# Squeeze-and-expand gate: the second x tile of each chunk loaded with D on the partitions, its transposes on TensorE left out

**Profiler page.** One profiled execution on the slowest core, in us unless ns is written; L12 is line 12 of the kernel. 1 busy time (PEld: TensorE's weight loads), 2 busy tenths in 40 slices (PEclk: granted clock), 3 DMA queues, 4 the chain that ended last, 5 costly groups with the idle time before them and its releaser, 6 DMA issues.

```text
span 758.3 us, 16508 instructions
## 1 busy us (share of the span) xinstructions
PE 720.9 (95%) x6404; PEld 711.7 (94%) x6404; DVE 528.1 (70%) x744; ACT 451.4 (60%) x678; POOL 443.1 (58%) x330
## 2 busy tenths in 40 slices
PE   2999799999999999999989999999999999999992
PEld 1999799999999999999989999999999999999992
DVE  3569867485567787878657857647556778787872
ACT  1455346456777657666665554645577765756662
POOL 2767588787898251515047878878789726161100
PEclk9999999999999999999999999999999999999996
DMA  9899919859436498988999998986943659898487
GB/s 320 248 304 299 316 63 306 299 197 329 143 112 166 151 341 312 329 312 279 390 385 324 319 388 272 315 274 213 336 118 112 168 174 347 301 342 309 167 334 304
DMA packets 153622, 203.16 MB, mean 268 GB/s; under 512 B 4496, under 2 KB 137168, under 8 KB 137168
## 3 DMA queue, kind: packets, MB, share of 16 engines
q1 hardware_dynamic: 144096, 134.95, 56.1%
q10 hardware_dynamic: 9456, 67.21, 22.4%
HBM read 135.04 MB, written 67.11 MB: 267 GB/s over the span
## 4 chain that ended last, share of the span: by engine, by line
PE 85%; DVE 6%; SPq 2%; issue 2%; DMA 2%; ACT 0%; POOL 0%
PE bank L377 29%; PE bank L363 26%; PE bank L336 13%; PE bank L319 13%; PE bank L346 4%; DVE raw L605 2%; DVE h L596 2%; DMA slot<-r_x 1%; SPq L231 1%; DMA raw<-L_rec_W 1%; DVE t2p L709 1%; SPq L198 1%; ACT spread L481 0%; DVE spread L682 0%; SPq L214 0%
## 5 line engine op out<-in xcount | busy, mean ns | idle before, releaser
L363 PE MATMUL bank<-turned,wt 128*128 128x128 f32 x2048 | 273.4, 277 | 3.5 <-DVE h L596 2.7
L363 PEld LDWEIGHTS bank<-turned,wt 128*128 128x128 f32 x2048 | 251.0, 193 | 4.7 <-issue 3.0
L283 POOL COPY packed<-slot 128x512 f32<-128x512 f32 x171 | 211.8, 1247 | 67.9 <-PE bank L319 48.7
L468 ACT ACTIVATE wt<-bank 128x512 f32<-128x512 f32 x256 | 152.0, 597 | 163.5 <-PE bank L336 158.5
L377 PE MATMUL bank<-wt,h 128*128 128x128 f32 x2048 | 246.0, 275 | 0.0
L377 PEld LDWEIGHTS bank<-wt,h 128*128 128x128 f32 x2048 | 236.9, 192 | 1.4
L596 DVE TENSOR_TENSOR h<-bank,h 128x512 f32<-128x512 f32 x192 | 131.5, 689 | 108.0 <-PE bank L363 108.0
L463 ACT ACTIVATE turned<-bank 128x512 f32<-128x512 f32 x256 | 152.1, 594 | 75.7 <-PE bank L319 75.6
L641 DVE TENSOR_TENSOR slot<-bank,spread 128x512 f32<-128x512 f32 x224 | 154.7, 691 | 51.8 <-PE bank L377 49.8
L274 POOL TENSOR_TENSOR raw<-raw,s2t 128x1024 f32<-128x1024 f32 x48 | 91.3, 1913 | 88.5 <-DMA raw<-L_rec_W 88.5
L336 PE MATMUL bank<-ident,raw 128*128 128x128 f32 x896 | 136.6, 276 | 5.6 <-DVE raw L605 4.4
(11 more groups left out here) (54 smaller groups left out, 198.7 us busy)
## 6 DMA issues: line engine op xcount, KB each, us to landing
slot<-r_x SPq DMA_DIRECT2D x64, 1024.0 KB, 8.3
raw<-L_rec_W SPq DMA_DIRECT2D x112, 512.0 KB, 7.0
out<-slot ACTq DMA_DIRECT2D x56, 1024.0 KB, 7.9
out<-spread ACTq DMA_DIRECT2D x8, 1024.0 KB, 8.8
turned<-L_rec_W SPq DMA_DIRECT2D x8, 512.0 KB, 7.2
packed<-L_rec_W SPq DMA_DIRECT2D x8, 512.0 KB, 8.0
spread<-L_rec_b SPq DMA_DIRECT2D x4, 32.0 KB, 5.6
spread<-L_rec_g SPq DMA_DIRECT2D x4, 32.0 KB, 5.4
```

The costliest lines, as they stand in the source:

```text
L283: nc.gpsimd.tensor_copy(packed_of(half, j, t, g)[:, :, :], x_tile(half, t)[:, :, g * GC:(g + 1) * GC].rearrange("p d c -> p c d")).then_in ...
L363: mm = nc.tensor.matmul(mm_bank[g % MM_BANKS][:, c * P:(c + 1) * P], wt_c[:, g * GC + c, :], turned[g % 2][:, c, :], start=True, stop=True)
L468: nc.scalar.activation(wt[:, g * BANK:(g + 1) * BANK], banks[g % len(banks)][:, :], ACT.Copy).then_inc(prep_copied, 1)
```

**Starting point.**

- time, median of 3: 757.17 us (757.07 to 761.91)
- the profiled execution's own time: 760.07 us
- its span in the trace: 758.3 us
- PE busy: 720.9 us (95%), 6404 instructions
- PE weight loads busy: 711.7 us (94%)
- DVE busy: 528.1 us (70%)
- ACT busy: 451.4 us (60%)
- GpSimd (POOL) busy: 443.1 us (58%)
- DMA moved: 203.16 MB in 153622 packets, mean 268 GB/s
- DMA queue of the loads (q1), share of 16 engines: 56.1%, 144096 packets, 134.95 MB
- DMA queue of the stores (q10), share of 16 engines: 22.4%, 9456 packets, 67.21 MB

**Task.**

```python
B, DIM, C = 256, 512, 64;  INTER = 128;  EPS = 1e-5
h = einsum('bdc,cid->bci', x, W1) + b1
h = relu((h - m1) * (g1 * rsqrt(v1 + EPS)) + be1)
y = einsum('bci,cdi->bcd', h, W2) + b2
y = (y - m2) * (g2 * rsqrt(v2 + EPS)) + be2
w = sigmoid(transpose(y, (0, 2, 1)))      # float32, [B, DIM, C], as x
```

**Change tried.** The second tile of every chunk in both halves is loaded with d on the partitions: for each d and each b one run of 64 channels, 256 bytes, where before a partition took one run of 8 KB for each quarter of the tile. GpSimd packs it as before, and TensorE uses the packed piece as the moving operand of the product, without the transpose and without ScalarE's copy. A packed buffer that holds such a group comes free when the product has read it. The waits that counted transposes are counted anew, and the loads into `packed` and `turned` for layer 2 both wait for the last product of the squeeze phase. The ScalarE loop over the middle chunks is unrolled.

```diff
+    DIRECT = [(half, j) for half in range(2) for j in range(4)]
...
+        def is_direct(half, j, t):
+            return t == LAST_T and (half, j) in DIRECT
+        tiles = [(half, j, t) for half in range(HALVES) for j in range(CHUNKS) for t in range(TILES)]
+        turned_tiles = [tile for tile in tiles if not is_direct(*tile)]
+        def packs(half, j, t, g):
+            return GROUPS * tiles.index((half, j, t)) + g + 1
         def turns(half, j, t, g):
-            return (TILES * GROUPS) * j + (N_PHASE * half + t * GROUPS + g + 1)
+            return GROUPS * turned_tiles.index((half, j, t)) + g + 1
...
-                sp.dma_start(x_tile(half, t)[:, p * n:(p + 1) * n, :],
-                             x[row:row + P, bass.ds(j * P + p * n, n), :]).then_inc(x_loaded[t], 16)
+                if is_direct(half, j, t):
+                    rows = x[row + p * n:row + (p + 1) * n, j * P:(j + 1) * P, :].rearrange("b d c -> d b c")
+                else:
+                    rows = x[row:row + P, j * P + p * n:j * P + (p + 1) * n, :]
+                sp.dma_start(x_tile(half, t)[:, p * n:(p + 1) * n, :], rows).then_inc(x_loaded[t], 16)
...
-                        sp.wait_ge(turn_made, turns(half, LAST_J, LAST_T, LAST_G))
+                        sp.wait_ge(group_made, products(half, 0, LAST_J, LAST_T, LAST_G))
...
-                if turns(half, j, t, g) > PACKED:
-                    pool.wait_ge(turn_made, turns(half, j, t, g) - PACKED)
+                before = packs(half, j, t, g) - 1 - PACKED
+                if before >= 0:
+                    tile = tiles[before // GROUPS]
+                    if is_direct(*tile):
+                        half_before, j_before, t_before = tile
+                        pool.wait_ge(group_made, products(half_before, 0, j_before, t_before, before % GROUPS))
+                    else:
+                        pool.wait_ge(turn_made, turns(*tile, before % GROUPS))
...
             def squeeze_tile(half, j, t, turn_next, between):
                 for g in range(GROUPS):
-                    if g < LAST_G:
+                    direct = is_direct(half, j, t)
+                    if g == LAST_G:
+                        turn_next()
+                    elif not direct:
                         turn(half, j, t, g + 1)
+                    if direct:
+                        pe.wait_ge(x_packed, packs(half, j, t, g))
                     else:
-                        turn_next()
-                    pe.wait_ge(turn_copied, turns(half, j, t, g))
+                        pe.wait_ge(turn_copied, turns(half, j, t, g))
+                    moving = packed_of(half, j, t, g) if direct else turned[g % 2]
...
                         mm = nc.tensor.matmul(mm_bank[g % MM_BANKS][:, c * P:(c + 1) * P],
-                                              wt_c[:, g * GC + c, :], turned[g % 2][:, c, :],
+                                              wt_c[:, g * GC + c, :], moving[:, c, :],
                                               start=True, stop=True)
...
-                with act.Fori(1, LAST_J) as j:
+                for j in range(1, LAST_J):
                     turned_chunk(j, nothing)
```

More of the change, by code:

```diff
@@ L143, in products @@
             return (TILES * GROUPS) * j + (N_PHASE * (2 * half + phase) + t * GROUPS + g + 1)
+        def is_direct(half, j, t):
[4 more added lines that the diff above has]
+            return GROUPS * tiles.index((half, j, t)) + g + 1
         def turns(half, j, t, g):
-            return (TILES * GROUPS) * j + (N_PHASE * half + t * GROUPS + g + 1)
+            return GROUPS * turned_tiles.index((half, j, t)) + g + 1
         def packed_of(half, j, t, g):
-            return packed[(turns(half, j, t, g) - 1) % PACKED]
+            return packed[(packs(half, j, t, g) - 1) % PACKED]
         def items(half, phase, j, g):
@@ L240, in _ @@
                         load_lot(half, 0, j + 1, q)
-                    sp.wait_ge(x_packed, turns(half, j, 0, LAST_G))
+                    sp.wait_ge(x_packed, packs(half, j, 0, LAST_G))
                     for p in range(PIECES):
@@ L244, in _ @@
                         load_lot(half, 0, j + 1, RAW + p)
-                    sp.wait_ge(x_packed, turns(half, j, LAST_T, LAST_G))
+                    sp.wait_ge(x_packed, packs(half, j, LAST_T, LAST_G))
                     for p in range(PIECES):
@@ L314, in turn @@
             def turn(half, j, t, g):
-                pe.wait_ge(x_packed, turns(half, j, t, g))
+                pe.wait_ge(x_packed, packs(half, j, t, g))
                 for c in range(GC):
@@ L353, in squeeze_tile @@
                 for g in range(GROUPS):
-                    if g < LAST_G:
+                    direct = is_direct(half, j, t)
+                    if g == LAST_G:
+                        turn_next()
+                    elif not direct:
                         turn(half, j, t, g + 1)
-                    else:
-                        turn_next()
-                    pe.wait_ge(turn_copied, turns(half, j, t, g))
+                    if direct:
+                        pe.wait_ge(x_packed, packs(half, j, t, g))
+                    else:
+                        pe.wait_ge(turn_copied, turns(half, j, t, g))
+                    moving = packed_of(half, j, t, g) if direct else turned[g % 2]
                     if t == 0:
@@ L394, in _, with turn_second @@
             for half in range(HALVES):
+                def turn_second(j):
+                    if not is_direct(half, j, LAST_T):
+                        turn(half, j, LAST_T, 0)
                 def squeeze_chunk(j, rest_of_first):
-                    squeeze_tile(half, j, 0, lambda: turn(half, j, LAST_T, 0), rest_of_first)
+                    squeeze_tile(half, j, 0, lambda: turn_second(j), rest_of_first)
                     squeeze_tile(half, j, LAST_T, lambda: turn(half, j + 1, 0, 0),
@@ L416, in _ @@
                     tr.then_inc(bn_turned, 1)
-                squeeze_tile(half, LAST_J, 0, lambda: turn(half, LAST_J, LAST_T, 0), nothing)
+                squeeze_tile(half, LAST_J, 0, lambda: turn_second(LAST_J), nothing)
                 def first_of_phase2(g):
@@ L481, in sigmoid, with copy_second @@
                 nc.scalar.activation(part, part, ACT.Sigmoid).then_inc(sigm_done, 1)
+            def copy_second(half, j):
+                if not is_direct(half, j, LAST_T):
+                    copy_turned(half, j, LAST_T, 0)
             def turned_tile(half, j, t, turned_next, between):
                 for g in range(GROUPS):
-                    if g < LAST_G:
+                    if g == LAST_G:
+                        turned_next()
+                    elif not is_direct(half, j, t):
                         copy_turned(half, j, t, g + 1)
-                    else:
-                        turned_next()
                     between(g)
@@ L527, in turned_chunk @@
                 def turned_chunk(j, rest_of_first, first=False):
-                    turned_tile(half, j, 0, lambda: copy_turned(half, j, LAST_T, 0), rest_of_first)
+                    turned_tile(half, j, 0, lambda: copy_second(half, j), rest_of_first)
                     def next_of_phase1(g):
@@ L559, in first_of_phase2 @@
                     relus(LAST_T, g)
-                turned_tile(half, LAST_J, 0, lambda: copy_turned(half, LAST_J, LAST_T, 0), lambda g: relus(0, g))
+                turned_tile(half, LAST_J, 0, lambda: copy_second(half, LAST_J), lambda g: relus(0, g))
                 turned_tile(half, LAST_J, LAST_T, nothing, first_of_phase2)
@@ L628, in output_tile @@
                 if type(k) is int and k == 0:
-                    dve.wait_ge(turn_made, turns(half, LAST_J, t, LAST_G))
+                    dve.wait_ge(x_packed, packs(half, LAST_J, t, LAST_G))
                 elif type(k) is int and k == LAST_J and t == LAST_T:
```

**Forecast.** TensorE was taken to bound the squeeze phase, then the second tile's load cycle, 44 to 46 us instead of 49.5. Half 0 gains about 9 us, half 1 about 10 less some 7, together 12: 745 us, range 726 to 796.

**Effect.** The edit cost 2.6% of the run time.

| | before | after |
|---|---|---|
| time, median | 757.75 us (4 runs, 757.07 to 761.91) | 778.88 us (4 runs, 775.37 to 781.67) |
| ratio to before, 95% interval | | 1.0265 (1.0207 to 1.0322) |
| span of the profiled execution | 758.3 us | 777.9 us |
| PE busy, instructions | 720.9 us, 6404 | 689.0 us, 5892 |
| ACT busy | 451.4 us | 386.5 us |

The account below looks back on a forecast made before the run.

Parts of the forecast that it names:

- The cost of a run of 256 bytes: Loads of the direct second tiles: 19 to 28 us estimated for each tile of 16,384 runs, 20.5 us taken.
- Its worse case: Direct tile loads: a 256-byte run costs as much as one of 512 bytes, 28 ns, so a tile takes 28 us.
- The price at the start of half 0: First chunk of half 0: the longer first load costs 10 us, in a stretch with the DMA at 95% or more.
- three gains of 3.5 us: Half 0, three chunks: each gains 3.5 us from the shorter cycle.
- the few us by which TensorE was late anyway: Start of half 0: TensorE was already late by a few us, counted as a gain against the longer first load.
- what the queue had idle: Start of half 0: idle time of the DMA queue, unsized, counted in to reach about 9 us gained.
- The start of half 1: Half 1: its first direct tile loads behind the outputs, costing some 7 us of a gain of about 10.
- The gain of a steady chunk: Steady squeeze chunk: TensorE needs 42.4 us, the second tile's single-buffer cycle 44 to 46 us, instead of 49.5.
- How many chunks gain: Squeeze phase: three chunks in each half gain, at most 7 us each, 42 us in all.
- The last chunk: Last chunk of a half: 16 copies and 8 scalings fill GpSimd for 31.5 us; TensorE would merely wait, no gain.
- The strongest way to the other side: Direct tiles take 28 us, DMA bounds six cycles, 4 us each, plus 9 at each start: near 798 us; slower 0.37.

**Why the prediction was wrong.**

It forecast 745 us, faster; the kernel takes 778.88 us, slower by 2.65%. That is inside the range that it gave, 726 to 796 us, but on the other side of the kernel before. The main cause is the second tile of the first chunk of each half. Its load in runs of 256 bytes stands in a stretch where the kernel waits for the DMA: at the start of half 0 the stage became 18.7 us longer, and in the first two chunks of half 1 11.9 us, of which not all is the load's. With only these two tiles loaded directly, in the new way, the kernel took 792.08 us (ratio 1.045); with only the other six it took 751.93 us (ratio 0.990), a gain.

Added up by stages, the prediction set 29 us of gains against prices of 17 us. The traces show 11.0 us of gains and 30.6 us of losses.

**The cost of a run of 256 bytes: right.** The prediction took 20.5 us for a tile, near a line through the times of a packet of 8 KB and of 512 bytes. The trace shows about 220 GB/s, 19.1 us, against 10 us for the old runs, and 18.6 ns for a run where the line gives 19. Its worse case, a floor of 28 ns a run, is not what the chip does. The Trainium skill, page "DMA: Bandwidth & Descriptors", section "Why small descriptors are slow (HBM only)", tells of a fixed overhead of about three cycles for each packet beside 256/32 of payload. By that rule 512 bytes lose less than 256, and the trace agrees in direction: 419, 290 and 220 GB/s for 8 KB, 512 and 256 bytes.

**The price at the start of half 0: the term that failed most.** The prediction charged 10 us, the extra DMA time of one tile, and set against it three gains of 3.5 us, the few us by which TensorE was late anyway and what the queue had idle, and came to 9 us won in half 0. Its terms don't give that: 10.5 less 10 is 0.5, and from 16 to 76 us TensorE was idle 3.1 us and the queue about 3 (share 0.95), so that even with both in full it would be 6.6. The stage grew by 18.7 us, and by 18.1 with the short runs and all the old transposes, so the load alone is enough for this price. It is more than the bytes and runs ask for: from 25 to 61 us the DMA share was 0.74, where before it was 1.01. SyncE's timeline after:

```profile
24.77 0.80 SPq L215 DMA_DIRECT2D slot<-r_x  x1
25.61 5.67 SPq L247 DMA_DIRECT2D spread<-L_rec_b  x1
31.33 0.59 SPq L247 DMA_DIRECT2D spread<-L_rec_g  x1
...
50.90 0.58 SPq L230 DMA_DIRECT2D raw<-L_rec_W  x1
51.69 0.74 SPq L215 DMA_DIRECT2D slot<-r_x  x1
52.47 6.35 SPq L247 DMA_DIRECT2D spread<-L_rec_b  x1
```

The same place before:

```profile
24.51 0.58 SPq L198 DMA_DIRECT2D slot<-r_x  x1
25.13 0.65 SPq L231 DMA_DIRECT2D spread<-L_rec_b  x1
...
38.96 0.58 SPq L214 DMA_DIRECT2D raw<-L_rec_W  x1
39.59 0.58 SPq L198 DMA_DIRECT2D slot<-r_x  x1
```

SyncE issues five small parameter loads behind each quarter of the tile. Behind a direct quarter the first of them took 4.2 to 6.4 us to issue (0.57 to 0.65 us behind an old one), and the others 0.59 us each, so the last lot of W1 of that chunk, which stands behind the third quarter, was issued at 50.9 us instead of 39.0. TensorE waited 6.44 and 3.78 us for the last lots, and GpSimd 9.86 us for the tile, where before it had waited 4.78:

```profile
47.52 1.12 PE L359 MATMUL bank<-ident,raw 128*128 128x128 f32 x4 [6.44 <-DVE raw L641]
56.41 0.66 PE L359 MATMUL bank<-ident,raw 128*128 128x128 f32 x4 [3.78 <-DVE raw L641]
60.49 1.09 POOL L306 COPY packed<-slot 128x512 f32<-128x512 f32 x1 [9.86 <-DMA slot<-r_x]
```

With the small loads moved to ScalarE's queue in both kernels, the first chunk was 11.0 us longer with the change instead of 18.7, 2 us more than the bare 9 us of the longer load. But that move also let both kernels start 11 us later, and without the small loads it was the weight lots behind direct quarters that took 4.18 and 6.82 us to issue. So the split of the 18.7 us into runs and queue order stays open. The lower clock during and after these waits (0.86 in the mean from 25 to 61 us) has a part too, which may be small: from 25 to 61 us an instruction of TensorE took 0.131 us (25.19 for 192), before 0.115 (34.09 for 296); for 192 instructions that makes 3 us, an estimate. No run measures it by itself.

**The start of half 1: foreseen at 7 us, chunks 0 and 1 lost 11.9.** The prediction saw the first direct tile load behind the outputs. That is what chunk 0 shows, 6.1 us longer: GpSimd waited 9.85 us for the tile, TensorE 4.91 us for its first packed piece. With the transposes left out and the old loads, chunk 0 was 0.4 us shorter. The prediction did not see that the queue stays behind for another chunk: before, the DMA share was already 0.93 from 420 to 480 us, after it 1.02. In chunk 1, 5.8 us longer, TensorE waited 8.07 us for one W1 lot, and the granted clock of the stretch averaged 0.89. This second part is not the short runs' alone: with the old loads and the transposes left out, chunk 1 was 5.1 us longer too, with a wait of 7.90 us; with the short runs and the old transposes it was 4.7 us longer. How the two share it is not shown. TensorE's timeline with the change:

```profile
433.46 2.08 PE L391 MATMUL bank<-packed,wt 128*128 128x128 f32 x8 [4.91 <-POOL packed L306]
466.40 1.12 PE L359 MATMUL bank<-ident,raw 128*128 128x128 f32 x4 [8.07 <-DVE raw L641]
```

**The gain of a steady chunk: right in size, for another reason.** The prediction put 42.4 us on a steady chunk for TensorE and 44 to 46 for the tile's single buffer and load, of 49.5. The steady chunk did take 46.7 us, 3.1 less, but mostly for another reason, so that the nearness is luck. With the transposes left out and the loads as before it took 45.9 us, and GpSimd waited for no load of the tile. What the load adds is then 0.8 us; with it GpSimd waited 2.05 us for the tile. The rest is VectorE beside GpSimd: VectorE works without a pause, and its scaling of a weight lot (1.22 us alone) takes 1.94 us beside GpSimd's copies, so that two groups take it 3.06 us, in which TensorE needs 2.65. GpSimd, whose copies grow from 1.08 to about 2.1 us beside the scaling, has no pause there either, and no run tells which of the two sets the pace. The Trainium skill, page "SBUF — State Buffer", section "🔬 SBUF: two separate sides", says that a VectorE operation with two SBUF inputs and a GpSimd operation that reads SBUF lock each other out of a shared pair of ports. The trace agrees: the scaling reads two operands of SBUF and grows to 1.94 us, the addition from PSUM, with one, stays at 0.64 to 0.69 us.

**How many chunks gain: three in each half were counted, it was about one.** Only chunk 2 of each half won much, 3.1 and 2.6 us; chunk 1 of half 0 won 1.0 us and chunk 1 of half 1 lost. Chunk 0 of half 0 could hardly win: with the transposes left out and the old loads it ended 4.2 us later than before, not earlier. VectorE also works through layer 2's parameters there (busy 13.8 of the 14 us from 61 to 75, before as well as with the transposes alone left out), which fits, but no run took that work away. With the old loads chunks 1 and 2 of half 0 and chunk 2 of half 1 won 3.7 to 3.9 us each. So the forecast of three times 3.5 us for each half had its size for chunk 2.

**The last chunk: right for GpSimd, a few us missed.** The prediction gave the last chunk of a half no gain. Its second tile is paced by GpSimd's 16 copies and 8 scalings, 31.4 us before and 31.1 after, and the whole chunk was 0.8 and 1.9 us longer. But what follows its last copy is shorter: 3.9 us less to the next half, and 3.1 us less to the end. The same 3.9 and 3.1 us came with the transposes left out and the old loads. The prediction had nothing here.

**The strongest way to the other side named the wrong mechanism.** The prediction gave 798 us, should each run of 256 bytes cost the 28 ns of one of 512. The slower time came at 19 ns for each run, mainly by the place of two of the eight tiles.

**What to carry to other kernels.**

Price a longer load by the stretch in which it stands: the same 9 us of DMA were free in a steady chunk of the old TensorE work and went with a loss of 18 us at the start. A DMA share near 1 at the start or between two phases is a warning, and the prologue deserves its own line of the sum with its issues read one by one. Before counting what TensorE saves, write down the pace of the next engine in the same tile, with its slow durations beside the others' work; here it left 3.9 of 7.1 us. And where a gain is a sum of small terms, see that the terms that have a row give the total.

**What was not expected of the hardware.**

The issue of a DMA behind one of 4,096 runs of 256 bytes (1 MB) took SyncE 4.2 to 6.4 us, against 0.57 to 0.65 us behind one of the same size in runs of 8 KB, and the DMA share over that stretch was 0.74 while loads were waiting in the program. With the small loads out of the way, weight lots behind such a piece took 4.18 and 6.82 us to issue. Where direct quarters followed one another without small loads between (147.3 to 170 us, most slices), they kept about 220 GB/s.
